# GpSimd's scatters and gathers written out, with the row numbers read in place

## The chip, the cores and the metric

The kernel runs on one core of one Trainium2 chip. The metric is the time of one execution on the device in microseconds (us), as the median of several runs; lower is better.

## The reference, cut to what matters

The program is one layer of a graph network with 1250 nodes of 768 numbers and 41250 edges, followed by a mixing layer and a feed-forward layer. Only the relational part touches the change:

```
seg  = edge_type * n + dst
agg  = segment_sum(x[src], seg, num_segments=N_REL * n)
cnt  = segment_sum(ones, seg, num_segments=N_REL * n)
mean = agg.reshape(N_REL, n, -1) / maximum(cnt, 1.0).reshape(N_REL, n, 1)
h1   = einsum('rni,rio->no', mean, W_rel) + x @ W_root + b_rgcn
...
deg  = segment_sum(ones, dst, num_segments=n) + 1.0
out  = segment_sum(xw[src] * norm[:, None], dst, num_segments=n)
```

The kernel uses that the mean and the product commute: it first forms `y[r] = x @ W_rel[r]` for all 34 relations (and two further matrices), and then sums, for each edge, the row `y[type, src]` divided by the count of (type, dst) into the row of `dst`.

## The kernel before, in words

**Order block.** VectorE sorts the edges by the tile of their target (10 tiles of 125 nodes). The result is `rec`, a view of the SBUF tile `records`: 125 partitions by 330 columns (EC), each with five numbers: the row of `y` to fetch, the source, the target in its tile, the type, and (field 4) the row of the table in HBM to which these four go.

**Relation block** (`relation_block`), from about 88 us on. TensorE works through 18 pairs of matrices; each pair gives 20 products (`rows_mm`, lines L142 to L145: 36 matmuls each), which ScalarE takes from PSUM into `ys` (L578) and SyncE stores to `y` in HBM (L549). SyncE loads the next matrix into `raw` (L552) behind the stores of each half pair; ScalarE and VectorE split it into a high part (L582) and a low part (L595). At the same time GpSimd **scatters** the records: 330 indirect DMAs (L684), one per column, of 125 rows of 16 bytes, to `scratch_table` in HBM. Ahead of each it copies the column into one of two small tiles `rcur` (L680), waits for its own copy, and scatters from there; the copy waits until the scatter two before has landed (`sct`).

After the first 8 pairs (COUNT_FROM) SyncE waits for all scatters and loads the sorted table back over `records` (L562, the view `table`: 128 partitions by blocks of 128 edges, four numbers each). From there on VectorE turns the table into one-hot matrices (L606 to L610), and TensorE multiplies them behind each product (`count_edges`, L654), which gives the counts. The first such product stands behind the first `rows_mm` of pair 8, and everything after it on TensorE is behind it in program order.

**Gather block** (`gather_block`), from about 2675 us on. The 344 blocks of 128 edges (NB) are taken two at a time, as 172 superblocks. GpSimd **gathers** the 128 rows of `y` of a block (393 KB, 128 rows of 3 KB) into one of eight tiles `yg` (L741); ahead of each it waits until the tile's former superblock has been summed (`mm`), copies 128 row numbers from `table` to a tile `row` (L738) and waits for that copy. TensorE, for a superblock: two transposes of the relations (L768), four small products (L776), and the sums (L788), which wait for the two gathers (`gl`). VectorE makes the selectors (L829, L832) and adds the sums to `acc` (L840, in tile `room`). `acc` itself is loaded by SyncE at the block's start (L729), with a bias behind it (L730), and the first add waits for both (`ld`).

All waits are on semaphores that the code counts by hand; no scheduler moves an instruction.

Of the kernel before, what the change touches and what calls it, by code (L numbers as in the profile page):

```python
# [13 lines left out]
U32 = mybir.dt.uint32  # L14
# [3 lines left out]
NT, T = 125, 10  # L18
# [3 lines left out]
EC = E // NT  # L22
R = 34
NREL = R + 2
EB = 128
G = 2
# [3 lines left out]
NB = NSB * G  # L30
# [10 lines left out]
FK = FF // 128  # L41
EPS = 1e-5
MAGIC = 12582912.0
COLS = [(0, 416), (416, 416), (832, 418)]


# [40 lines left out]
def _build(nc, a, out, scr, top):  # L87
# [7 lines left out]
    def sem(name):  # L95
        live.append(nc.alloc_semaphore(name=name))
        return live[-1]
# [7 lines left out]
    def sems(name, n):  # L105
        return [sem(f"{name}{i}") for i in range(n)]
# [252 lines left out]
    tab, tab_rows = scr["table"], scr["table"].rearrange("(q b) f -> q b f", q=EB)  # L359
# [8 lines left out]
    rec = records[0:NT, 0:EC * 5].rearrange("p (c f) -> p c f", f=5)  # L368
    table = records[:, 0:NBP * 4].rearrange("p (b f) -> p b f", f=4)
# [150 lines left out]
    def relation_block():  # L520
        with ExitStack() as ctx:  # L521
            sb = allocate(ctx)
            ys = [sb(f"ys{s}", [NT, D]) for s in range(2)]
            rcur = [sb(f"rcur{s}", [NT, 5]) for s in range(2)]
            cur = [sb(f"c_cur{s}", [EB, G, 4]) for s in range(2)]
            src = [sb(f"c_src{s}", [EB, G, N + R], F16) for s in range(2)]
            dst = [sb(f"c_dst{s}", [EB, G, NT], F16) for s in range(2)]
            deg, tmp = sb("deg", [NT, T]), sb("c_tmp", [NT, T])
            ld, hi, lo, mm, ev = (sem("rel_" + n) for n in ("loaded", "high", "low", "product", "taken"))
            yst, sct, cp = sems("y_stored", 2), sems("scattered", 2), sem("record_copied")  # L530
            tl, ch, hot, cm, fl, sq = (sem("cnt_" + n) for n in ("table_loaded", "chain", "onehot", "product", "added", "sqrt"))
            block = ctx.enter_context(nc.Block())
            weights = rel_weights
# [6 lines left out]
            @block.sync  # L540
            def _(sp):
                sp.dma_start(raw[:, :, :], weights[1]).then_inc(ld, 16)

                def pair(p, row, following):
                    for s in range(2):
                        for t in range(T):
                            n = s * T + t
                            sp.wait_ge(ev, p * PT + n + 1 + FREE)
                            sp.dma_start(row(n), ys[n % 2][:, :]).then_inc(yst[n % 2], 16)  # L549
                        if following is not None:  # L550
                            sp.wait_ge(lo, p * 2 + s + 1)
                            sp.dma_start(raw[:, :, :], following(s)).then_inc(ld, 16)  # L552

                def pairs(p0, p1):
                    with sp.Fori(p0, p1) as p:
                        pair(p, lambda n: yv[bass.ds(p * PT + n, 1)].rearrange("a p d -> (a p) d"),
                             lambda s: weights[bass.ds(p * 2 + s + 2, 1)].rearrange("a p k n -> (a p) k n"))

                pairs(0, COUNT_FROM)
                for s in range(2):  # L560
                    sp.wait_ge(sct[s], 16 * (EC // 2))
                sp.dma_start(table[:, :, :], tab_rows).then_inc(tl, 16)  # L562
                pairs(COUNT_FROM, PAIRS - 2)
                pair(PAIRS - 2, lambda n: yv[(PAIRS - 2) * PT + n],
                     lambda s: chunked((a["L0_gnn_W_root"], a["L0_mix_w_qkv"])[s]))
                pair(PAIRS - 1, lambda n: yv[(PAIRS - 1) * PT + n], None)
                for s in range(2):
                    sp.wait_ge(yst[s], 16 * (NREL * T // 2))
# [105 lines left out]

            @block.gpsimd
            def _(pool):
                def scatter(c, s, first):
                    if not first:
                        pool.wait_ge(sct[s], c * 16)
                    nc.gpsimd.tensor_copy(rcur[s][:, :].bitcast(U32),  # L680
                                          rec[:, bass.ds(c * 2 + s, 1), :].rearrange("p a f -> p (a f)").bitcast(U32)).then_inc(cp, 1)
                    pool.wait_ge(cp, c * 2 + s + 1)
                    pool.nop(nofuse=True)
                    pool.indirect_dma_start(out=tab, out_offset=bass.IndirectOffsetOnAxis(rcur[s][:, 4:5].bitcast(U32), 0),  # L684
                                            in_=rcur[s][:, 0:4], in_offset=None).then_inc(sct[s], 16)

                scatter(0, 0, True)
                scatter(0, 1, True)
                with pool.Fori(1, EC // 2) as c:
                    scatter(c, 0, False)  # L690
                    scatter(c, 1, False)
                for s in range(2):
                    pool.wait_ge(sct[s], 16 * (EC // 2))

    relation_block()
    xform.close()

# [4 lines left out]
    def gather_block():  # L702
        with ExitStack() as ctx:
            sb = allocate(ctx)
            SL = 4 * G
            PIECES = 8
            yg = [sb(f"yg{s}", [EB, D]) for s in range(SL)]
            row = [sb(f"row{s}", [EB, 1], U32) for s in range(SL)]
            cur = [sb(f"g_cur{s}", [EB, G, 4]) for s in range(4)]
            rel = sb("g_rel", [EB, NBP, R], F16)  # L710
            relt = [sb(f"g_relt{s}", [R, G, EB], F32R) for s in range(2)]
# [4 lines left out]
            iota32 = sb("iota32", [EB, NT])  # L716
            gl = sems("rows_gathered", SL)
            it = sem("gat_inverse_transposed")
            cp, ld, ch, hot, ip, trn, rt, vv, sl, mm, fl = (sem("gat_" + n) for n in (
                "row_copied", "loaded", "chain", "onehot", "inverse_parts", "transposed", "relation_rows", "weights",  # L720
                "selector", "product", "added"))
            block = ctx.enter_context(nc.Block())

# [7 lines left out]

            @block.gpsimd
            def _(pool):
                def fetch(i, s, first):

                    if not first:
                        pool.wait_ge(mm, (i - 1) * (SL // G) + s // G + 1)
                    nc.gpsimd.tensor_copy(row[s][:, :], table[:, bass.ds(i * SL + s, 1), 0:1].rearrange("p a f -> p (a f)").bitcast(U32)).then_inc(cp, 1)  # L738
                    pool.wait_ge(cp, i * SL + s + 1)
                    pool.nop(nofuse=True)  # L740
                    pool.indirect_dma_start(out=yg[s][:, :], out_offset=None, in_=y,  # L741
                                            in_offset=bass.IndirectOffsetOnAxis(row[s][:, :], 0)).then_inc(gl[s], 16)

                for s in range(SL):
                    fetch(0, s, True)
                with pool.Fori(1, NB // SL) as i:
                    for s in range(SL):
                        fetch(i, s, False)

            @block.scalar  # L750
            def _(act):
# [108 lines left out]
    with ExitStack() as ctx:  # L860
        sb = allocate(ctx)
# [227 lines left out]
    with ExitStack() as ctx:  # L1089
        sb = allocate(ctx)  # L1090
# [181 lines left out]
    def cols_block(tag, ah, al, weight, oc, bias_dram, sink, kc=KC, then=None):  # L1272

        with ExitStack() as ctx:
# [19 lines left out]
            def _(act):  # L1294
# [7 lines left out]
                for o in range(oc):  # L1302
                    if o + 2 < oc:
                        high(o + 2)
                    for c in range(3):
                        n = 3 * o + c
                        act.wait_ge(mm, n + 1)
                        sink(o, slice(COLS[c][0], COLS[c][0] + COLS[c][1]), psum[:, n % 8, 0:COLS[c][1]], bias[:, o:o + 1]).then_inc(ev, 1)

# [227 lines left out]
    with ExitStack() as ctx:  # L1537
        sb = allocate(ctx)
# [94 lines left out]
    with ExitStack() as ctx:  # L1633
        sb = allocate(ctx)
        fh, fl2 = sb("f_high", [128, FK, N], F32R), sb("f_low", [128, FK, N], F32R)
        with ExitStack() as c2:
# [3 lines left out]
            f = room[0][:, 0:FK * N].rearrange("p (k n) -> p k n", k=FK)  # L1640
# [40 lines left out]
```

## Time and profile before

| | us |
|---|---|
| median of three runs (4546.91 to 4549.38) | 4547.12 |
| span of the profiled execution | 4551.4 |
| TensorE busy in that span | 3971.0 |
| GpSimd busy in that span | 947.2 |
| relation block up to the first count | 88 to 1213 |
| gather block | 2675 to 3405 |

The profiled execution has no time of its own beside its span; the span lies 4.3 us above the median of the runs. In the page a digit string shows the busy share in tenths of 40 equal slices, each 114 us long. "A <- B" in a list of waits means that A sat idle until B ended.

### The profile page before, as it was taken

To read this page: it belongs to the slowest core of one execution; us is meant where nothing else is said; L and a number is where in the kernel's file an instruction comes from. 1 tells how busy PE (TensorE), PEld (TensorE's weight loads), DVE (VectorE), ACT (ScalarE), POOL (GpSimd) and SP (SyncE) were. 2 spreads that over 40 slices of the span, in tenths; PEclk is the share of its full clock that TensorE was granted. 3 is DMA by queue.
4 is the path that set the end of the run, shared out by engine and by line. 5 is a ranking of instruction groups with operands and counts; after the bars stand their busy time and mean duration, and the time that the engine had idled before them with its cause. 6 is when DMAs were issued, how large, how long until landed. Compare 5 with 4: busy or idle time off the path is not lost. (4 is left out here: it accounts for less than half of the span.)

```text
span 4551.4 us, 59127 instructions
## 1 busy us (share of the span) xinstructions
PE 3971.0 (87%) x21016; PEld 3531.5 (78%) x21016; DVE 1659.5 (36%) x3189; ACT 763.3 (17%) x1129; POOL 947.2 (21%) x1363
## 2 busy tenths in 40 slices
PE   3999999997399999999999969999989773889746
PEld 3999999997399999999999955454549663787635
DVE  6000000000245454545454214444443486314353
ACT  3111111111011111111111111111112110022201
POOL 1444444444300000000000025555540000000000
PEclk9999999998699999999999979999999885899967
DMA  3333333332122222222222236676751022111212
GB/s 96 101 87 103 103 102 101 86 103 86 25 89 77 93 73 92 75 93 74 93 73 95 78 110 190 197 202 198 202 173 42 3 72 80 56 39 43 58 43 92
DMA packets 147800, 432.09 MB, mean 95 GB/s; under 512 B 24274, under 2 KB 31561, under 8 KB 147679
## 3 DMA queue, kind: packets, MB, share of 16 engines
q1 hardware_dynamic: 109599, 294.27, 19.9%
q0 software_dynamic: 38080, 136.33, 11.4%
q8 instruction: 60, 0.98, 0.1%
q14 instruction: 61, 0.50, 0.0%
HBM read 275.17 MB, written 155.01 MB: 95 GB/s over the span
## 5 line engine op out<-in xcount | busy, mean ns | idle before, releaser
L142 PE MATMUL psum<-r_wh,ath 128*125 128x384 f32 x4320 | 1487.2, 344 | 3.5 <-PEq L646 3.5
L143 PE MATMUL psum<-r_wl,ath 128*125 128x384 f32 x4320 | 1459.5, 338 | 0.0
L145 PE MATMUL psum<-r_wh,atl 128*125 128x384 f32 x4320 | 1108.3, 338 | 0.0
L142 PEld LDWEIGHTS psum<-r_wh,ath 128*125 128x125 f32 x4320 | 802.4, 186 | 12.4 <-PEq L646 3.7
L143 PEld LDWEIGHTS psum<-r_wl,ath 128*125 128x125 f32 x4320 | 800.9, 185 | 0.1
L145 PEld LDWEIGHTS psum<-r_wh,atl 128*125 128x125 f32 x4320 | 780.3, 186 | 0.1
L578 ACT ACTIVATE ys<-psum 125x768 f32<-125x768 f32 x360 | 291.8, 811 | 1961.6 <-PE psum L145 1944.2
L788 PE MATMUL psum<-yg,g_sel 128*125 128x384 f32 x1376 | 524.2, 511 | 24.4 <-DMA yg<-scratch_y,row 19.8
L684 POOL DMA_INDIRECT scratch_table<-rcur x330 | 447.7, 1357 | 296.5 <-POOL rcur L680 275.2
L595 DVE TENSOR_TENSOR r_wl<-r_raw,r_wh 128x4608 fp32r<-128x4608 f32 x35 | 173.6, 4961 | 902.8 <-ACT r_wh L582 900.4
L618 DVE TENSOR_TENSOR count<-count,psum 125x1284 f32 x180 | 268.3, 1491 | 572.5 <-PE psum L654 572.5
L788 PEld LDWEIGHTS psum<-yg,g_sel 128*125 128x125 f32 x1376 | 234.8, 188 | 220.0 <-DMA yg<-scratch_y,row 104.4
L738 POOL COPY row<-records 128x1 uint32 (+1 forms) x344 | 79.8, 232 | 1496.6 <-POOLq L521 1471.7
L741 POOL DMA_INDIRECT yg<-scratch_y,row x344 | 333.1, 968 | 275.4 <-POOL row L738 223.4
L654 PE MATMUL psum<-c_src,c_dst 128*125 128x428 f16 x1080 | 226.8, 345 | 106.0 <-DVE c_src L610 106.0
L840 DVE TENSOR_TENSOR room<-room,psum 125x768 f32 x172 | 164.1, 954 | 364.2 <-PE psum L788 363.5
L654 PEld LDWEIGHTS psum<-c_src,c_dst 128*125 128x125 f16 x1080 | 146.5, 136 | 146.8 <-DVE c_src L610 106.4
L608 DVE TENSOR_SCALAR c_src<-iota,c_cur 128x1250 f16<-128x1250 f16 x362 | 197.3, 545 | 6.4
L582 ACT ACTIVATE r_wh<-r_raw 128x4608 fp32r<-128x4608 f32 x35 | 141.9, 4055 | 192.3 <-DMA r_raw<-in_L_gnn_W_rel 182.6
L758 ACT ACTIVATE g_inv<-inv_parts 34x252 fp32r x174 | 72.1, 414 | 599.3 <-PE psum L768 599.1
L680 POOL COPY rcur<-records 125x5 uint32 (+1 forms) x330 | 82.3, 250 | 374.1 <-DMA scratch_table<-rcur 289.6
L776 PE MATMUL psum<-g_inv,g_relt 34*128 34x126 f32 x696 | 116.2, 288 | 23.8 <-DVE g_sel L832 23.1
(343 smaller groups left out, 3480.0 us busy)
## 6 DMA issues: line engine op xcount, KB each, us to landing
scratch_y<-ys SPq DMA_DIRECT2D x360, 375.0 KB
r_raw<-in_L_gnn_W_rel SPq DMA_DIRECT2D x34, 2304.0 KB, 11.8
room<-scratch_y SPq DMA_DIRECT2D x2, 3750.0 KB
yg<-scratch_y,row POOLq DMA_INDIRECT x344, 4.3
scratch_table<-rcur POOLq DMA_INDIRECT x330, 5.1
xs<-in_x SPq DMA_DIRECT2D x5, 750.0 KB
room<-in_x SPq DMA_DIRECT2D x10, 375.0 KB
scratch_x<-room SPq DMA_DIRECT2D x10, 375.0 KB
```

What stands on the lines that cost most here:

```text
L142: nc.tensor.matmul(o, lh, rh, start=start, stop=False)
L143: nc.tensor.matmul(o, lh, rl, start=False, stop=False)
L145: last = nc.tensor.matmul(o, ll, rh, start=False, stop=stop)
L578: nc.scalar.activation(halves(ys[n % 2][:, :]), wide(n % 2), ACT.Copy).then_inc(ev, 1)
L595: return nc.vector.tensor_tensor(wl[s][:, :, :], raw[:, :, :], wh[s][:, :, :].bitcast(F32), ALU.subtract)
L608: nc.vector.tensor_scalar(src[s][:, g, 0:N], iota16[:, :], cur[s][:, g, 1:2], None, ALU.is_equal)
L618: nc.vector.tensor_tensor(o, o, psum[0:NT, 4:7, 0:CB], ALU.add).then_inc(fl, 1)
L654: last = nc.tensor.matmul(psum[0:NT, 4 + i, 0:CB], dst[s][:, g, :], src[s][:, g, i * CB:(i + 1) * CB], start=(g == 0), stop=(g == G - 1))
L684: pool.indirect_dma_start(out=tab, out_offset=bass.IndirectOffsetOnAxis(rcur[s][:, 4:5].bitcast(U32), 0), in_=rcur[s][:, 0:4], in_offset=N ...
L741: pool.indirect_dma_start(out=yg[s][:, :], out_offset=None, in_=y, in_offset=bass.IndirectOffsetOnAxis(row[s][:, :], 0)).then_inc(gl[s], 16)
L788: last = nc.tensor.matmul(psum[0:NT, 2 * s + h, 0:HALF], sel[q][:, g, :], yg[slot][:, h * HALF:(h + 1) * HALF], start=(g == 0), stop=(g == ...
L840: nc.vector.tensor_tensor(o, o, wide(s), ALU.add).then_inc(fl, 1)
```

## The change

The two small tiles `rcur` and the eight tiles `row` go, and with them the copies, GpSimd's wait for its own copy and the `nop` behind it. Each indirect DMA reads its row numbers in place, from a column of `rec` or of `table`, and the scatter also its data. The two loops of GpSimd are written out: 330 and 344 instructions in a row, with constant waits. The scatters go round over 8 semaphores in place of 2, so that a scatter waits for the one eight before; a gather's wait for its tile (`mm`) is the same as before. SyncE's wait ahead of the table's load is for 8 semaphores in place of 2.

```diff
+SCATTERS = 8
...
-            yst, sct, cp = sems("y_stored", 2), sems("scattered", 2), sem("record_copied")
+            yst, sct = sems("y_stored", 2), sems("scattered", SCATTERS)
...
-                for s in range(2):
-                    sp.wait_ge(sct[s], 16 * (EC // 2))
+                for s in range(SCATTERS):
+                    sp.wait_ge(sct[s], 16 * len(range(s, EC, SCATTERS)))
...
-                def scatter(c, s, first):
-                    if not first:
-                        pool.wait_ge(sct[s], c * 16)
-                    nc.gpsimd.tensor_copy(rcur[s][:, :].bitcast(U32),
-                                          rec[:, bass.ds(c * 2 + s, 1), :].rearrange("p a f -> p (a f)").bitcast(U32)).then_inc(cp, 1)
-                    pool.wait_ge(cp, c * 2 + s + 1)
-                    pool.nop(nofuse=True)
-                    pool.indirect_dma_start(out=tab, out_offset=bass.IndirectOffsetOnAxis(rcur[s][:, 4:5].bitcast(U32), 0),
-                                            in_=rcur[s][:, 0:4], in_offset=None).then_inc(sct[s], 16)
...
+                for c in range(EC):
+                    s = c % SCATTERS
+                    if c >= SCATTERS:
+                        pool.wait_ge(sct[s], 16 * (c // SCATTERS))
+                    pool.indirect_dma_start(out=tab, out_offset=bass.IndirectOffsetOnAxis(rec[:, c, 4:5].bitcast(U32), 0),
+                                            in_=rec[:, c, 0:4], in_offset=None).then_inc(sct[s], 16)
...
-                    if not first:
-                        pool.wait_ge(mm, (i - 1) * (SL // G) + s // G + 1)
-                    nc.gpsimd.tensor_copy(row[s][:, :], table[:, bass.ds(i * SL + s, 1), 0:1].rearrange("p a f -> p (a f)").bitcast(U32)).then_inc(cp, 1)
-                    pool.wait_ge(cp, i * SL + s + 1)
-                    pool.nop(nofuse=True)
...
+                for b in range(NB):
+                    s = b % SL
+                    if b >= SL:
+                        pool.wait_ge(mm, (b - SL) // G + 1)
                     pool.indirect_dma_start(out=yg[s][:, :], out_offset=None, in_=y,
-                                            in_offset=bass.IndirectOffsetOnAxis(row[s][:, :], 0)).then_inc(gl[s], 16)
+                                            in_offset=bass.IndirectOffsetOnAxis(table[:, b, 0:1].bitcast(U32), 0)).then_inc(gl[s], 16)
```

GpSimd's program of before, at the scatters: the two ahead of the loop and the loop's body (`scratch_table` is the table in HBM, `scattered0` and `scattered1` the semaphores `sct`).

```order
17 L680 COPY rcur<-records 125x5
18 L684 DMA scratch_table<-rcur 46336x4 [waits record_copied]
19 L680 COPY rcur<-records 125x5
20 L684 DMA scratch_table<-rcur 46336x4 [waits record_copied]
21 L689 UNCONDITIONAL_BRANCH
22 L689 ISA
23 L680 ISA [waits scattered0]
24 L680 COPY rcur<-records 125x5
25 L682 REGISTER_ALU
26 L684 DMA scratch_table<-rcur 46336x4 [waits record_copied]
```

The same place in the changed program:

```order
17 L681 DMA scratch_table<-records 46336x4 x8
18 L681 DMA scratch_table<-records 46336x4 [waits scattered0]
19 L681 DMA scratch_table<-records 46336x4 [waits scattered1]
20 L681 DMA scratch_table<-records 46336x4 [waits scattered2]
21 L681 DMA scratch_table<-records 46336x4 [waits scattered3]
```

Between two scatters nothing is left but a wait for the scatter eight before; the data and the row numbers come from `records` itself.

GpSimd's program of before, at the gathers: the last two ahead of the loop and the start of its body (`gat_product` is `mm`).

```order
49 L738 COPY row<-records 128x1
50 L741 DMA yg<-scratch_y,row 128x768 [waits gat_row_copied]
51 L746 UNCONDITIONAL_BRANCH
52 L746 ISA
53 L738 ISA [waits gat_product]
54 L738 COPY row<-records 128x1
55 L739 REGISTER_ALU
56 L741 DMA yg<-scratch_y,row 128x768 [waits gat_row_copied]
```

And the whole of the changed program's gathers:

```order
342 L728 DMA yg<-scratch_y,records 128x768 x8
343 L728 DMA yg<-scratch_y,records 128x768 [waits gat_product] x336
```

The copies, the register operations of the loop and the wait for the copy are gone; the order of the gathers and what each waits for stand as they were. On the other engines nothing moves but the wait ahead of the table's load.

## Rows read from the trace of the kernel before

**Rows 1.** The page: busy time of each engine, and TensorE's busy tenths.

```profile
PE 3971.0 (87%) x21016; PEld 3531.5 (78%) x21016; DVE 1659.5 (36%) x3189; ACT 763.3 (17%) x1129; POOL 947.2 (21%) x1363
...
PE   3999999997399999999999969999989773889746
```

**Rows 2.** The list of waits: total us, times, longest us.

```profile
POOL rcur L680 <- DMA scratch_table<-rcur: 289.6, 139, 5.1
...
POOL yg L741 <- POOL row L738: 223.4, 287, 0.9
...
DVE c_cur L606 <- DMA records<-scratch_table: 151.1, 1, 151.1
...
PE psum L654 <- DVE c_src L610: 106.0, 1, 106.0
```

**Rows 3.** Timeline around the first count: start, us, instruction [idle before <- releaser].

```profile
1101.79 0.42 SPq L552 DMA_DIRECT2D r_raw<-in_L_gnn_W_rel  x1
...
1106.08 0.52 PE L145 MATMUL psum<-r_wh,atl 128*125 128x384 f32 x2
...
1113.10 4.04 ACT L582 ACTIVATE r_wh<-r_raw 128x4608 fp32r<-128x4608 f32 x1 [5.57 <-DMA r_raw<-in_L_gnn_W_rel]
...
1203.00 1.20 POOL L684 DMA_INDIRECT scratch_table<-rcur  x1 [0.87 <-POOL rcur L680]
1205.67 0.37 SPq L562 DMA_DIRECT2D records<-scratch_table  x1
...
1210.77 0.17 DVE L606 COPY c_cur<-records 128x8 f32<-128x8 f32 x1 [151.07 <-DMA records<-scratch_table]
...
1212.64 2.40 PE L654 MATMUL psum<-c_src,c_dst 128*125 128x428 f16 x6 [106.04 <-DVE c_src L610]
```

**Rows 4.** The scatters, line L684: ns min/median/max, first and last start, landing.

```profile
L684 POOL DMA_INDIRECT scratch_table<-rcur x330: 1202/1206/5899, 88.7 to 1203.0; - x165
...
DMA to landing us min/median/max: 2.5/5.1/10.5
```

**Rows 5.** Timeline of VectorE and GpSimd during one split of a matrix.

```profile
1054.74 4.96 DVE L595 TENSOR_TENSOR r_wl<-r_raw,r_wh 128x4608 fp32r<-128x4608 f32 x1 [58.55 <-ACT r_wh L582]
1055.18 5.60 POOL L684 DMA_INDIRECT scratch_table<-rcur  x1 [0.87 <-POOL rcur L680]
...
1060.78 0.20 POOL L680 COPY rcur<-records 125x5 uint32 x1
```

**Rows 6.** Timeline of TensorE's weight loads: the transposes that begin three superblocks.

```profile
2734.87 0.11 PEld L768 LDWEIGHTS psum<-identh,g_rel 128*34 x2 [0.55 <-issue]
...
2759.93 0.11 PEld L768 LDWEIGHTS psum<-identh,g_rel 128*34 x2 [0.55 <-issue]
...
3390.39 0.11 PEld L768 LDWEIGHTS psum<-identh,g_rel 128*34 x2 [0.55 <-issue]
```

**Rows 7.** Timeline of GpSimd: two gathers that follow each other.

```profile
2736.07 0.97 POOL L741 DMA_INDIRECT yg<-scratch_y,row  x1 [0.78 <-POOL row L738]
...
2738.02 0.97 POOL L741 DMA_INDIRECT yg<-scratch_y,row  x1 [0.78 <-POOL row L738]
```

**Rows 8.** The gathers, line L741: landing.

```profile
DMA to landing us min/median/max: 3.7/4.3/8.1
```

**Rows 9.** Stretches: us, busy of PE, PEld, DVE, ACT, POOL; PEclk, DMA share, GB/s.

```profile
2712.00:2729.00 17.00, 0.24 (x1) 0.25 (x2) 0.77 (x3) 0.00 (x0) 0.48 (x1) 0.50 0.36 133
...
2735.00:3394.00 659.00, 635.38 (x2365) 335.13 (x2364) 277.76 (x676) 114.57 (x336) 385.87 (x664) 1.00 0.69 198
```

**Rows 10.** Timeline of SyncE and VectorE at the gather block's start.

```profile
2675.87 0.28 SPq L729 DMA_DIRECT2D room<-scratch_y  x1
...
2681.53 13.44 DVE L823 TENSOR_TENSOR g_rel<-records,iota 128x1530 f16<-128x1530 f32 x8
...
2727.81 0.17 DVE L829 COPY g_cur<-records 128x8 f32 x1 [31.14 <-DMA g_bias<-in_L_gnn_b_rgcn]
```

**Rows 11.** Groups of the stretch 88 to 214 us: busy us, mean ns, idle before.

```profile
L142 PE MATMUL psum<-r_wh,ath 128*125 128x384 f32 x237 | 80.8, 341 | 3.5 <-PEq L646 3.5
```

More of the change, by code:

```diff
@@ L523, in relation_block @@
             ys = [sb(f"ys{s}", [NT, D]) for s in range(2)]
-            rcur = [sb(f"rcur{s}", [NT, 5]) for s in range(2)]
             cur = [sb(f"c_cur{s}", [EB, G, 4]) for s in range(2)]
@@ L676, in _ @@
             def _(pool):
-                def scatter(c, s, first):
-                    if not first:
-                        pool.wait_ge(sct[s], c * 16)
-                    nc.gpsimd.tensor_copy(rcur[s][:, :].bitcast(U32),
-                                          rec[:, bass.ds(c * 2 + s, 1), :].rearrange("p a f -> p (a f)").bitcast(U32)).then_inc(cp, 1)
-                    pool.wait_ge(cp, c * 2 + s + 1)
-                    pool.nop(nofuse=True)
-                    pool.indirect_dma_start(out=tab, out_offset=bass.IndirectOffsetOnAxis(rcur[s][:, 4:5].bitcast(U32), 0),
-                                            in_=rcur[s][:, 0:4], in_offset=None).then_inc(sct[s], 16)
[L687 to L693, printed above, removed]
+                for c in range(EC):
[4 more added lines that the diff above has]
+                                            in_=rec[:, c, 0:4], in_offset=None).then_inc(sct[s], 16)
+                for s in range(SCATTERS):
+                    pool.wait_ge(sct[s], 16 * len(range(s, EC, SCATTERS)))
     relation_block()
@@ L707, in gather_block @@
             yg = [sb(f"yg{s}", [EB, D]) for s in range(SL)]
-            row = [sb(f"row{s}", [EB, 1], U32) for s in range(SL)]
             cur = [sb(f"g_cur{s}", [EB, G, 4]) for s in range(4)]
@@ L718, in gather_block @@
             it = sem("gat_inverse_transposed")
-            cp, ld, ch, hot, ip, trn, rt, vv, sl, mm, fl = (sem("gat_" + n) for n in (
-                "row_copied", "loaded", "chain", "onehot", "inverse_parts", "transposed", "relation_rows", "weights",
+            ld, ch, hot, ip, trn, rt, vv, sl, mm, fl = (sem("gat_" + n) for n in (
+                "loaded", "chain", "onehot", "inverse_parts", "transposed", "relation_rows", "weights",
                 "selector", "product", "added"))
@@ L733, in _ @@
             def _(pool):
-                def fetch(i, s, first):
-                    if not first:
-                        pool.wait_ge(mm, (i - 1) * (SL // G) + s // G + 1)
-                    nc.gpsimd.tensor_copy(row[s][:, :], table[:, bass.ds(i * SL + s, 1), 0:1].rearrange("p a f -> p (a f)").bitcast(U32)).then_inc(cp, 1)
-                    pool.wait_ge(cp, i * SL + s + 1)
-                    pool.nop(nofuse=True)
-                    pool.indirect_dma_start(out=yg[s][:, :], out_offset=None, in_=y,
-                                            in_offset=bass.IndirectOffsetOnAxis(row[s][:, :], 0)).then_inc(gl[s], 16)
[L744 to L748, printed above, removed]
+                for b in range(NB):
+                    s = b % SL
+                    if b >= SL:
+                        pool.wait_ge(mm, (b - SL) // G + 1)
+                    pool.indirect_dma_start(out=yg[s][:, :], out_offset=None, in_=y,
+                                            in_offset=bass.IndirectOffsetOnAxis(table[:, b, 0:1].bitcast(U32), 0)).then_inc(gl[s], 16)
             @block.scalar
```

## The prediction

> **What bounds the kernel now.** I read the page first. TensorE is busy for 3971.0 of 4551.4 us and in most slices at nine tenths or more, while GpSimd is busy for 947.2 us [rows 1]. So GpSimd can cost time only where TensorE waits for what it moves. The digit string has one dip within the relation block, a 3 in the eleventh slice, and the list of waits names it: once, for 106.0 us, TensorE waits for the first one-hot matrices, and behind that VectorE waits 151.1 us for the table [rows 2].
>
> The timeline shows what is late there. TensorE ends the first product of pair 8 at 1106.6. The last scatter is issued at 1203.0, the table's load at 1205.67, VectorE has the table at 1210.77, and TensorE counts from 1212.64 [rows 3]. So the scatters end that wait. They run from 88.7 to 1203.0 [rows 4], which is 1114.3/329 = 3.39 us each, though one keeps GpSimd busy for 1.21 us only [rows 4]. The rest is the copy (0.20), the wait for it (0.87) [rows 5] and the wait until the scatter two before has landed, 289.6 us in all [rows 2].
>
> The second place is the gather block. From 2734.87 to 2759.93 TensorE goes through seven superblocks without a wait, at 3.58 us each. Those begin a stretch of 168 that ends at 3390.39, at 655.5/168 = 3.902 us each [rows 6]. GpSimd starts a gather every 1.95 us there (2736.07 to 2738.02), two per superblock, so 3.90: its own cycle of 0.97 for the gather and 0.98 for copy and wait [rows 7]. TensorE looks busy for 635 of 659 us in this stretch [rows 9], since a matmul that waits in the pipeline hides part of the wait; the period tells more than the busy share. GpSimd's pace sets it. Of the wait for the copy, 223.4 us stand in the list [rows 2].
>
> **The change part by part.** *Scatters.* The copy (0.20) and the wait for it (0.87) go, and eight scatters may be under way in place of two. What lies between two scatters without a copy no row shows. From below it is nothing: copies start the moment the DMA ahead of them ends (1055.18 + 5.60 = 1060.78, [rows 5]). From above it is the whole of today's 1.07. I take 0.05, by the copy's start, which is the nearest row of an instruction that needs nothing from the one ahead. The landing doesn't bind: at 1.26 us each, eight take 10.1, against a landing of 5.1 in the median and 10.5 at most [rows 4]. To this comes VectorE: the scatter that meets the 4.96 us of a split lasts 5.60 in place of 1.21 [rows 5], and some seven splits fall in. So the scatters take 330 x 1.26 + 7 x 4.4 = 447 us, and with the upper bound 330 x 2.28 + 11 x 4.4 = 801. They end between 535 and 890. Both are well ahead of 1101.8, so the unknown gap costs nothing here; the cover is pair 0 to 7 of the matmuls. It would be gone at (1101.8 - 88.7 - 70)/330 = 2.9 us per scatter or more.
>
> What is late next is the load of the table itself. SyncE issues it in program order behind the stores of pair 7 and the load of the next matrix, at 1101.79 + 0.42 [rows 3], so at about 1102.3. That matrix (2304 KB) is there at 1113.10 [rows 3]; the table alone lands 5.1 us after its issue (1205.67 to 1210.77). The table is there at 1113.1 at the least, if the two overlap fully, and at 1113.1 + 5.1 = 1118.2 at the most. At the pace of the matrix (2304 KB in 11.3 us) its 724 KB are 3.6 us, less what is fixed in these 11.3; I take 1116.5. VectorE's one-hot matrices take 1212.64 - 1210.77 = 1.9, so TensorE counts from 1118.4 (1115.0 to 1120.1). **First term: 1212.64 - 1118.4 = 94.2 us (92.5 to 97.6).** Behind the load stand only the stores of pair 8, which come later anyway. The wait that is left, 1106.6 to 1118.4, is not worth more than its 11.8 us.
>
> *Gathers.* The copy and its wait go (0.98 of 1.95 us). Between two gathers the gap is again unknown: from nothing to today's 0.98. A superblock then costs GpSimd between 1.94 and 3.90 us. At 0.05, it is 2.04, below TensorE's 3.58, and it stays below up to a gap of 3.58/2 - 0.97 = 0.82. If only the copy went and the whole 0.78 stayed, the pace would be 3.50, still under TensorE's. So TensorE becomes the bound: 168 x 3.58 = 601.4 in place of 655.5. **Second term: 54.1 us.** A tile is refilled once its superblock is summed and is needed three superblocks later, 10.7 us, against 2.0 us of issue and a landing of 4.3, 8.1 at most [rows 8]. The DMA engines are at 0.69 of their time at 198 GB/s [rows 9]; at 3.58 they come to 0.69 x 3.90/3.58 = 0.75.
>
> A rule of the Trainium skill speaks against the change, and can be left out of the sum. DMA: Bandwidth & Descriptors (Anatomy of one DMA, the GpSimd path) fits a DMA of this path as about 2.0 us fixed plus its bytes at 436 GB/s. As a pace, that is an estimate of 2.9 us for a gather of 393 KB, 998 us for the 344, and the block would be slower than now. The trace has a gather every 1.95 us and a landing of 4.3 [rows 7, 8], so the fixed part is delay, not pace, and by the rows the sum stands.
>
> *The gather block's start.* GpSimd is held while VectorE runs eight operations from 2681.53 to 2694.97, and VectorE's first add waits for `acc` and the bias until 2727.81, loads that SyncE issued at 2675.87 [rows 10]. More gathers now start ahead of the 13 us, but no more than twelve in all before that add, as now. Between 2712 and 2729, with hardly a gather left to issue, the DMA engines are busy for 0.36 of their time [rows 9], which is what 5.8 of 16 engines would give. The load is bound by a few engines, and these have the same bytes to move up to 2728 in either order. I take 0; it could be -5 to +8.
>
> The same page of the Trainium skill (Why a DMA increments its semaphore by 16) says that a DMA runs on the largest number up to 16 that divides both slow sizes, which for 125 partitions is 5. The trace's 5.8 agrees with it. Without it, a load spread over all 16 might come earlier once the gathers lie elsewhere, and up to 23 us would be to be had.
>
> *Written out.* 330 and 344 instructions run once each instead of a loop. TensorE runs its first pair, 88 to 214 us, as straight code: 237 matmuls of one line alone, of 341 ns each, and with one wait of 3.5 us in all [rows 11]. GpSimd needs one instruction per microsecond, so I take 0.
>
> **Sum.** 94.2 + 54.1 = 148.3 us, against a span of 4551.4: 4403.1. The span stands 4.3 us above the median of the runs, 4547.1, so the median comes to **4398.8 us**. A measurement of this kernel tells a change from none at about 0.2%, 9 us.
>
> **The rivals.** *The gap stays (0.10).* The 0.98 us between two gathers is GpSimd's own turn-round from one indirect DMA to the next, and the copy only lay in it. Then the gathers keep 1.95 us and give nothing, the scatters run at 2.28 and give their 94.2 all the same: 4547.1 - 94.2 = 4452.9. For it: the gap is so constant (0.87, 0.78). Against it: GpSimd starts its copies at once. The Trainium skill's page Perfetto Trace Analysis (DMA Instruction, SWDGE) says that such an instruction has no start mark of its own and that its record ends with the last descriptor, so work may hide ahead of the record; no row here shows it.
>
> *The transfers bind the gathers (0.12).* At 220 GB/s landings grow and TensorE waits now and then: between 3.58 and 3.90 us, for 4402 to 4450. Against it are the three quarters of the time of the DMA engines, for it that an average hides the slowest of sixteen.
>
> *The start gets shorter (0.07).* `acc` comes earlier, up to 15 us: 4384 to 4394.
>
> *The scatters stay late (0.04).* With eight under way the landing grows to 24 us, 8 x 3; only the gathers help: 4547.1 - 54.1 = 4493. Today's maximum of 10.5 speaks against it.
>
> *Slower: instruction supply (0.04).* Each indirect DMA, run once from straight code, waits for p us for its fetch. A gather then takes 0.97 + p, a scatter 1.21 + p. Up to p of about 1.7 the scatters are hidden; the gathers lose 344 x (0.97 + p - 1.95), and the whole is slower from 344 x (p - 0.98) > 94 + 9, so from p = 1.28 on. At p = 2, near the shortest landing of 2.5 [rows 4], gathers cost +351. The scatters end at 88.7 + 330 x 3.21 + 50 = 1198, some 5 us sooner than now: 4547 + 351 - 5 = 4893. TensorE's straight code [rows 11] speaks against it.
>
> *Nothing changes (0.03).* The index read in place takes as long as copy and wait did, 1 us more per DMA, and scatters still wait for landings: 4547.
>
> **How the numbers follow.** The likeliest case, both terms in full, has 0.60: 4398.8, with 4389 to 4409 as its own range. The range of 4386 to 4455 takes in the partly bound gathers, the gap that stays and half of the shorter start; outside are the three last rivals and some of the start. Faster: 0.60 + 0.10 + 0.12 + 0.07 + 0.04 = 0.93. Slower 0.04, same 0.03.
>
> **What would show it.** In the profile after, no copies on GpSimd; scatters of 1.2 us that end by 535 to 890 us; the wait of TensorE at L654 at 12 us instead of 106; superblocks every 3.58 us to the end, TensorE not waiting for `yg`, and GpSimd waiting for TensorE's sums instead; the add's wait until some 52 us into the block as before. I am wrong if the gathers still start 1.9 us apart, if scatters reach past 1100 us, if TensorE waits for `yg` while GpSimd is ahead, or if splits on ScalarE wait longer for `raw` while the scatters are dense.

## The result and the profile after

The changed kernel takes 4406.03 us in the median of four runs (4403.68 to 4406.97), against 4547.01 for the kernel before (4546.48 to 4549.38): a ratio of 0.9687, with a 95% interval of 0.9675 to 0.9699. The forecast was 4398.8 with a range of 4386 to 4455. The time is in the range, and in the likeliest case's own (4389 to 4409), 7.2 us above the forecast.

The page of the changed kernel answers to [rows 1]: GpSimd is busy for 184 us less, TensorE for 29 us less, and the 3 in the eleventh slice has gone.

```profile
PE 3941.7 (89%) x21016; PEld 3543.5 (80%) x21016; DVE 1663.1 (38%) x3189; ACT 762.2 (17%) x1129; POOL 763.6 (17%) x689
...
PE   2999999999999999999999959999989572989746
POOL 1888840000000000000000025555520000000000
```

The scatters' line (ns min/median/max, first and last start, landing), as in [rows 4]: they now end at 610 us.

```profile
L681 POOL DMA_INDIRECT scratch_table<-records x330: 1182/1187/5267, 88.9 to 609.1; - x165
...
DMA to landing us min/median/max: 2.4/4.8/10.2
```

The timeline around the first count, as in [rows 3]. The table's load (L562) stands behind the matrix's and lands at 1118.6; TensorE waits 10.2 us where it waited 106.0.

```profile
1105.43 0.42 SPq L552 DMA_DIRECT2D r_raw<-in_L_gnn_W_rel  x1
1106.32 0.82 SPq L562 DMA_DIRECT2D records<-scratch_table  x1
...
1118.60 0.17 DVE L606 COPY c_cur<-records 128x8 f32<-128x8 f32 x1 [55.14 <-DMA records<-scratch_table]
...
1120.48 2.40 PE L654 MATMUL psum<-c_src,c_dst 128*125 128x428 f16 x6 [10.23 <-DVE c_src L610]
```

TensorE's weight loads in the gather block: the transposes that begin the fourth and the last superblock, as in [rows 6].

```profile
2644.05 0.13 PEld L749 LDWEIGHTS psum<-identh,g_rel 128*34 x2 [1.08 <-issue]
...
3245.61 0.11 PEld L749 LDWEIGHTS psum<-identh,g_rel 128*34 x2 [0.55 <-issue]
```

That is 601.56/168 = 3.581 us per superblock, against 3.902. GpSimd's timeline at the start of the block, as in [rows 7] and [rows 10]: 0.30 us between two gathers, one gather held for 14.29 us, and later a wait for TensorE's sums (L769) in every superblock.

```profile
2587.01 0.95 POOL L728 DMA_INDIRECT yg<-scratch_y,records  x1 [0.30 <-issue]
2588.27 14.29 POOL L728 DMA_INDIRECT yg<-scratch_y,records  x1 [0.30 <-issue]
2602.86 0.95 POOL L728 DMA_INDIRECT yg<-scratch_y,records  x1 [0.30 <-issue]
...
2655.25 0.94 POOL L728 DMA_INDIRECT yg<-scratch_y,records  x1 [1.39 <-PE psum L769]
2656.50 0.94 POOL L728 DMA_INDIRECT yg<-scratch_y,records  x1 [0.30 <-issue]
```

Two stretches, with the columns of [rows 9]: while the add waits for `acc`, and in the steady part, where TensorE is busy throughout and the DMA engines are at 0.73.

```profile
2620.00:2636.00 16.00, 0.00 (x0) 0.00 (x0) 0.00 (x0) 0.00 (x0) 0.00 (x0) 0.50 0.30 115
2650.00:3246.00 596.00, 596.00 (x2333) 341.06 (x2331) 276.60 (x665) 113.02 (x332) 310.05 (x329) 1.00 0.73 218
```

The ledger of the two spans (4551.4 and 4405.0, 146.4 apart), worked out from such rows of both traces: TensorE comes to the first count 3.6 us later; its wait there is 95.8 us shorter; the rest of the relation block 1.2 shorter; the start of the gather block, up to the fourth superblock, 2.6 longer; the 168 superblocks 54.0 shorter; what follows 1.6 shorter.

### The profile page after: what moved, and what is told of

Same layout as the page of the kernel before. It is cut to its first block and busy times, and to the rows that moved or that the text cites. A ratio compares the mean times of both kernels' runs of the same rounds, so it can differ in the third digit from the quotient of the medians.

```text
span 4405.0 us, 55711 instructions
## 1 busy us (share of the span) xinstructions
PE 3941.7 (89%) x21016; PEld 3543.5 (80%) x21016; DVE 1663.1 (38%) x3189; ACT 762.2 (17%) x1129; POOL 763.6 (17%) x689
## 5 line engine op out<-in xcount | busy, mean ns | idle before, releaser
L728 POOL DMA_INDIRECT yg<-scratch_y,records x344 | 338.3, 983 | 2288.9 <-POOLq L522 1973.0
L769 PE MATMUL psum<-yg,g_sel 128*125 128x384 f32 x1376 | 493.7, 502 | 0.3 <-issue 0.3
L681 POOL DMA_INDIRECT scratch_table<-records x330 | 421.1, 1276 | 185.6 <-issue 185.2
L769 PEld LDWEIGHTS psum<-yg,g_sel 128*125 128x125 f32 x1376 | 246.0, 189 | 153.5 <-issue 3.8
L654 PE MATMUL psum<-c_src,c_dst 128*125 128x428 f16 x1080 | 226.6, 345 | 10.2 <-DVE c_src L610 10.2
L757 PEld LDWEIGHTS psum<-g_inv,g_relt 34*128 34x128 f32 x696 | 91.6, 189 | 44.8 <-DVE g_sel L813 26.0
L813 DVE SCALAR_TENSOR_TENSOR g_sel<-iota,g_cur,psum 128x125 f32<-128x125 f32 x348 | 104.4, 342 | 21.2
```

What stands on the lines that cost most here:

```text
L654: last = nc.tensor.matmul(psum[0:NT, 4 + i, 0:CB], dst[s][:, g, :], src[s][:, g, i * CB:(i + 1) * CB], start=(g == 0), stop=(g == G - 1))
L757: last = nc.tensor.matmul(psum[:, 6 + s, g * EB:g * EB + NT + 1], relt[s][:, g, :], inv[s][:, part, :], start=(part == 0), stop=(part == 1))
L769: last = nc.tensor.matmul(psum[0:NT, 2 * s + h, 0:HALF], sel[q][:, g, :], yg[slot][:, h * HALF:(h + 1) * HALF], start=(g == 0), stop=(g == ...
```

## The experiments

Each is timed against the kernel before on its own chip. There were three such chips, on which the kernel before took 4548.6, 4546.3 and 4546.5 us. "Over" or "under the changed kernel" means against 4406.03 us, which is from another chip, unless a run beside it is named. Each half of the change by itself comes first.

**Scatters only.** The changed kernel with GpSimd's gathers as before:

```diff
-                for b in range(NB):
-                    s = b % SL
...
+                for s in range(SL):
+                    fetch(0, s, True)
+                with pool.Fori(1, NB // SL) as i:
+                    for s in range(SL):
+                        fetch(i, s, False)
```

> The scatters as in the changed kernel, the gathers as before (loop, copy, wait). If the two gains are separate and add up, as the two traces read, this gives the scatters' part alone: in the traces the first count moved from 1212.6 to 1120.4, so about 92 us, 4455 us, with a gather every 1.95 us and a superblock every 3.90. The rival, that the gain hangs on one common cause (less copying on GpSimd in all), would leave the two parts unequal to their sum: this kernel then lands more than 5 us away from 4455.

Measured: 4457.86 us (4454.96 to 4459.42), ratio 0.9798 [0.9781, 0.9814].

**Gathers only.** The kernel before with the changed kernel's gathers.

> The gathers as in the changed kernel, the scatters as before. If the parts add up: the 168 superblocks fall from 3.90 to 3.58 us, 54 us, and the wait of 106 us ahead of the first count stays, so about 4493 us. It also tells where the 2.6 us went that the start of the gather block lost: if they come from the gathers' earlier start, they are here too (the add's wait for acc near 33 us, not 31).

Measured: 4495.20 us (4492.94 to 4496.74), ratio 0.9883 [0.9867, 0.9900]. Against 4548.6 on that chip the halves give 90.7 and 53.4 us, together 144.1, and the whole gives 141.0 on its own chip. The runs of one kernel lie 3 to 8 us apart, so within that the halves add, and neither is seen to hang on the other. VectorE's wait for `acc` answers the question on the 2.6 us too: it is 33.0 us here and in the changed kernel, and 31.1 with the scatters only and before, so the loss at the start goes with the gathers.

**Written out, with the copies.** This was to show that the copies are the cost, and it showed the opposite:

```diff
+            rcur = [sb(f"rcur{s}", [NT, 5]) for s in range(SCATTERS)]
...
+                    nc.gpsimd.tensor_copy(rcur[s][:, :].bitcast(U32), rec[:, c, :].bitcast(U32)).then_inc(cp, 1)
+                    pool.wait_ge(cp, c + 1)
-                    pool.indirect_dma_start(out=tab, out_offset=bass.IndirectOffsetOnAxis(rec[:, c, 4:5].bitcast(U32), 0),
-                                            in_=rec[:, c, 0:4], in_offset=None).then_inc(sct[s], 16)
+                    pool.indirect_dma_start(out=tab, out_offset=bass.IndirectOffsetOnAxis(rcur[s][:, 4:5].bitcast(U32), 0),
+                                            in_=rcur[s][:, 0:4], in_offset=None).then_inc(sct[s], 16)
...
+                    nc.gpsimd.tensor_copy(row[s][:, :], table[:, b, 0:1].bitcast(U32)).then_inc(cp, 1)
+                    pool.wait_ge(cp, b + 1)
...
-                                            in_offset=bass.IndirectOffsetOnAxis(table[:, b, 0:1].bitcast(U32), 0)).then_inc(gl[s], 16)
+                                            in_offset=bass.IndirectOffsetOnAxis(row[s][:, :], 0)).then_inc(gl[s], 16)
```

> Everything written out with constants and with eight scatters under way, but the copies and the waits for them are back (eight tiles rcur and row). If the copy and its wait are what sets the gathers' pace, a gather starts every 1.9 us as before, a superblock takes 3.8 to 3.9, and the gathers give 0 to 10 us; the scatters go at about 2.3 us each, end near 880 us, well ahead of the table's load, and give their 92: about 4450 us. The rival says that the loop's register operations were the cost; then this kernel is near the changed one, 4406 us.

Measured: 4403.56 us (4400.57 to 4404.01), ratio 0.9678 [0.9662, 0.9694]: as fast as the changed kernel, with every copy and every wait for a copy back in place. Its GpSimd timeline tells why: behind the copy there is a gap of 0.27 us, and not 0.78 as in [rows 7].

```profile
3000.86 0.18 POOL L732 COPY row<-records 128x1 uint32<-128x1 uint32 x1 [0.72 <-PE psum L775]
3001.31 0.96 POOL L734 DMA_INDIRECT yg<-scratch_y,row  x1 [0.27 <-POOL row L732]
3002.28 0.19 POOL L732 COPY row<-records 128x1 uint32<-128x1 uint32 x1
3002.75 0.97 POOL L734 DMA_INDIRECT yg<-scratch_y,row  x1 [0.27 <-POOL row L732]
```

A gather could start every 0.19 + 0.27 + 0.97 = 1.43 us here, two in 2.9 us, so GpSimd has to wait for TensorE (0.72). My expectation had left out that this kernel drops the loops, and with them also the `nop` behind each wait for a copy.

**The nop.** The same kernel, with the nop back:

```diff
                     pool.wait_ge(cp, c + 1)
+                    pool.nop(nofuse=True)
...
                     pool.wait_ge(cp, b + 1)
+                    pool.nop(nofuse=True)
```

> The kernel of e3 (written out, with copies, eight under way) and again the nop behind each wait for a copy, as the kernel before has it. In e3 the gap from copy to DMA was 0.27 to 0.30 us, in the kernel before 0.78 to 0.87, and it was 0.78 there also in the first four gathers, which have constant waits and no register operation. So the theory is that the nop costs the 0.5 us: then a gather starts every 1.9 us, a superblock takes 3.8 to 3.9, about 4455 us, 50 more than e3. The rival, the loop's register operations, gives no change: 4404 us.

Measured: 4459.68 us (4457.84 to 4463.06), ratio 0.9812 [0.9795, 0.9828], 54.1 us over the same kernel without the nop, run beside it on the same chip (4405.60, below). Its timeline has the old gap and the old pace, though its scatters and gathers have neither a loop nor a loop's register operations:

```profile
2999.42 0.97 POOL L736 DMA_INDIRECT yg<-scratch_y,row  x1 [0.78 <-POOL row L733]
3000.40 0.19 POOL L733 COPY row<-records 128x1 uint32<-128x1 uint32 x1
3001.37 0.97 POOL L736 DMA_INDIRECT yg<-scratch_y,row  x1 [0.78 <-POOL row L733]
```

So the nop costs 0.5 us each time, and in the gather block that 0.5 us is the whole gain. With it GpSimd sets the pace at 3.89 us per superblock, without it TensorE does at 3.58. What the scatters gain is there with the nop too: the last one starts at 901.8 us, 2.47 us each, ahead of the table's load. The nop was taken away in written-out code only; a loop without it was not tried.

**Two scatters under way.** The changed kernel with one number changed:

```diff
-SCATTERS = 8
+SCATTERS = 2
```

> The changed kernel with SCATTERS = 2. A scatter starts when the one two before has landed, 5.1 us after its start, so two take about 5.2 us: 2.6 each, the last one near 990 us, still ahead of the table's load at 1105. So the gain of the scatters doesn't hang on the eight semaphores: 4404 to 4406 us. If the dense scatters are what delays the loads of the matrices (13.5 us instead of 12.0 from issue to use), these loads are back near 12 us here and the 3 us lost between 150 and 600 us with them. The rival, that landings bind (3 us or more per scatter), gives an end after 1105 and 10 to 60 us more, 4415 to 4465.

Measured: 4426.87 us (4424.27 to 4432.42), ratio 0.9736 [0.9720, 0.9752], some 21 us over the changed kernel. My estimate of 5.2 us for two was wrong, and the rival, that landings bind, holds. Its scatters, GpSimd's waits for them, and four scatters in a row:

```profile
L681 POOL DMA_INDIRECT scratch_table<-records x330: 1182/1187/5860, 88.0 to 1130.9; - x165
...
POOL scratch_table L681 <- DMA scratch_table<-records: 533.8, 157, 6.1
...
PE psum L654 <- DVE c_src L610: 32.2, 1, 32.2
...
704.10 1.19 POOL L681 DMA_INDIRECT scratch_table<-records  x1 [3.02 <-DMA scratch_table<-records]
705.60 1.19 POOL L681 DMA_INDIRECT scratch_table<-records  x1 [0.30 <-issue]
710.86 1.19 POOL L681 DMA_INDIRECT scratch_table<-records  x1 [4.07 <-DMA scratch_table<-records]
712.35 1.18 POOL L681 DMA_INDIRECT scratch_table<-records  x1 [0.30 <-issue]
```

That is 1042.9/329 = 3.17 us per scatter, against 3.39 before. Without copy, nop and loop, but with two under way, only 0.2 us per scatter goes. The scatters fall into pairs, the second right behind the first, and then GpSimd waits for the landing of the first. The median landing of 5.3 us would give 2.65 per scatter, so it is too low a price for this wait. The last scatter starts some 26 us after SyncE could have loaded the table.

**Three under way.** SCATTERS = 3.

> The changed kernel with SCATTERS = 3: a scatter every 1.7 us instead of 1.5, the last one near 680 us. If delays of the matrices' loads grow with the density of scatters, the loads take a little less than the 13.5 us, and the time is 0 to 2 us under 4406; by itself it is the check that the number of semaphores hardly matters.

Measured: 4405.09 us (4400.95 to 4405.75), ratio 0.9687 [0.9674, 0.9700], the changed kernel's time. The last scatter starts at 831 (2.26 us each) and not near 680, since the landing was priced too low here too; 831 is early enough.

**The kernel before, with six under way.** Loop, copies and nops stay; only the number of `rcur` tiles and semaphores grows.

```diff
-            rcur = [sb(f"rcur{s}", [NT, 5]) for s in range(2)]
+            rcur = [sb(f"rcur{s}", [NT, 5]) for s in range(SCATTERS)]
...
-                with pool.Fori(1, EC // 2) as c:
-                    scatter(c, 0, False)
-                    scatter(c, 1, False)
+                with pool.Fori(1, EC // SCATTERS) as c:
+                    for s in range(SCATTERS):
+                        scatter(c, s, False)
```

> The kernel before, loop, copies and nop kept, with six tiles rcur and six semaphores instead of two for the scatters. Nothing is read in place. If the number of scatters under way is what brings the scatters' part of the gain, a scatter takes 2.3 us, the last one starts near 900, and the first count moves up as in the changed kernel: 4455 to 4458 us. The rival, that reading in place is needed for it, leaves 4530 to 4547.

Measured: 4458.53 us (4456.32 to 4461.88), ratio 0.9809 [0.9792, 0.9825]: 88 us of the scatters' 91, with nothing read in place and the nop in its place. The row:

```profile
L685 POOL DMA_INDIRECT scratch_table<-rcur x330: 1198/1203/5886, 88.4 to 901.7; - x165
```

**The changed kernel and the copies, side by side.** The changed kernel and that of the third experiment once more, on the chip of the nop's experiment and of the last one.

> The changed kernel itself, on the same chip as e9 and e14, to compare with: 4403 to 4407 us.

> The kernel of e3 again, beside the changed kernel on one chip. If reading in place is worth nothing once there is no nop and eight are under way, the two are within 0.1%; if the less dense scatters (1.7 us in place of 1.5) spare the matrices' loads, this one is 1 to 3 us the faster.

Measured: 4406.06 (4400.98 to 4407.71) and 4405.60 us (4402.90 to 4408.50). The ratios are 0.9690 [0.9674, 0.9706] and 0.9689 [0.9673, 0.9705]. Reading in place is worth nothing that this measurement can tell. The 1 to 3 us by which less dense scatters might have made the second kernel faster don't come out either.

**The table early.** The wait that is left ahead of the first count:

```diff
-                pairs(0, COUNT_FROM)
+                pairs(0, 6)
                 for s in range(SCATTERS):
                     sp.wait_ge(sct[s], 16 * len(range(s, EC, SCATTERS)))
                 sp.dma_start(table[:, :, :], tab_rows).then_inc(tl, 16)
-                pairs(COUNT_FROM, PAIRS - 2)
+                pairs(6, PAIRS - 2)
```

> The changed kernel, with the wait for the scatters and the table's load moved from behind pair 7 to behind pair 5 (about 850 us; the scatters end at 610). If the wait that is left ahead of the first count (10.2 us) is the table's load queued behind the matrix's, it goes, and with it the half clock behind it (some 3 us): 10 to 13 us less, about 4394 us. The rival, that VectorE's one-hot matrices or something else is late there, leaves 4406.

Measured: 4392.47 us (4390.97 to 4394.86), ratio 0.9663 [0.9650, 0.9677]. The wait has left the list. The kernel is 13.6 us under the changed kernel, and 12.6 under the one with three under way, which ran on the same chip; 10 to 13 were expected. The same two stretches of the changed kernel and of this one (columns of [rows 9]) show what the wait cost, its own length and the clock behind it:

```profile
1103.00:1116.00 13.00, 7.24 (x42) 6.92 (x40) 0.00 (x0) 1.62 (x2) 0.00 (x0) 0.97 0.71 260
1116.00:1130.00 14.00, 9.52 (x41) 8.87 (x42) 6.74 (x22) 4.04 (x1) 0.00 (x0) 0.66 0.11 39
```

```profile
1103.00:1116.00 13.00, 13.00 (x77) 12.69 (x75) 3.28 (x8) 1.59 (x3) 0.00 (x0) 1.00 0.63 223
1116.00:1130.00 14.00, 14.00 (x81) 13.50 (x80) 6.57 (x16) 5.14 (x3) 0.00 (x0) 1.00 0.23 73
```

Behind the wait the granted clock is 0.66 in the mean of the second stretch, between its levels of 1.2 and 2.4 GHz; without it, it is 1.00 throughout.

**acc cut in two.**

```diff
-                sp.dma_start(acc[:, :, :], tiled(y[R * N:(R + 1) * N, :])).then_inc(ld, 16)
-                sp.dma_start(bias[:, :], spread(a["L0_gnn_b_rgcn"], NT)).then_inc(ld, 16)
+                for p0, p1 in ((0, 112), (112, NT)):
+                    sp.dma_start(acc[p0:p1, :, :], tiled(y[R * N:(R + 1) * N, :])[p0:p1, :, :]).then_inc(ld, 16)
+                for p0, p1 in ((0, 112), (112, NT)):
+                    sp.dma_start(bias[p0:p1, :], spread(a["L0_gnn_b_rgcn"], p1 - p0)).then_inc(ld, 16)
...
-                dve.wait_ge(ld, 32)
+                dve.wait_ge(ld, 64)
```

> The changed kernel, with the loads of acc and of the bias each cut in two, partitions 0 to 111 and 112 to 124. If the load of 125 partitions goes over few engines (read from the DMA share of 0.36 in its last stretch), the first part now goes over all sixteen and the add's wait of 33 us falls to 5 to 15 us; TensorE's wait of 25.6 us shrinks by as much: 15 to 25 us less, 4381 to 4391 us. The rival, that the memory or the gathers bind the load, leaves 4403 to 4409.

Measured: 4377.94 us (4373.35 to 4378.45), ratio 0.9626 [0.9613, 0.9639], 28 us under the changed kernel, more than the 15 to 25 expected. The wait of VectorE in the changed kernel and here:

```profile
DVE g_cur L810 <- DMA g_bias<-in_L_gnn_b_rgcn: 33.0, 1, 33.0
```

```profile
DVE g_cur L812 <- DMA g_bias<-in_L_gnn_b_rgcn: 7.5, 1, 7.5
```

The same bytes beside the same gathers are there 25 us sooner once the partitions are 112 and 13 and not 125. While VectorE holds GpSimd, no new gather is issued and the load is nearly alone; the DMA engines' share in that stretch, in the changed kernel and here (columns of [rows 9]):

```profile
2594.00:2602.00 8.00, 0.03 (x1) 0.06 (x1) 7.93 (x8) 0.00 (x0) 8.00 (x1) 0.50 0.32 125
```

```profile
2593.00:2601.00 8.00, 0.00 (x0) 0.00 (x0) 7.99 (x6) 0.00 (x0) 8.00 (x1) 0.50 1.02 269
```

With 125 partitions about a third of the engines' time is used, and with the load cut all of it, at more than twice the GB/s. So the load was bound by the few engines that it was spread over.

**All three.**

> The last three together: table early, acc and bias cut, three scatters under way. If the waits are independent, the gains add: 10 to 13 and 15 to 25 and 0 to 2, so 4368 to 4381 us, faster than both kernels. If a shorter start of the gather block only moves the wait to the gathers, it is less than the sum of the parts.

Measured: 4364.46 us (4362.72 to 4366.66), ratio 0.9599 [0.9586, 0.9612], the fastest of all, 41.6 us under the changed kernel. The table early and the cut load give 13.6 and 28.1, together 41.7, and three under way gives nothing clear of the scatter: they add.

## Why the prediction was right, and where it was not

*What bounds.* Right: both places, and both waits. GpSimd's chain ended the wait ahead of the first count, and its pace set the superblocks'. Changed one at a time they give 91 and 53 us.

*First term, 94.2 us (92.5 to 97.6).* TensorE counts from 1120.5 in place of 1212.6, which is 92.2 us, just under the term's own range. The wait that is left was put at 11.8 us and is 10.2. The table is there at 1118.6 where 1116.5 was taken, but everything there is shifted, and from the matrix's load on the table takes 13.2 us in place of 14.7. What the term left out is the other side: TensorE comes to that point 3.6 us later than before (1110.2 in place of 1106.6). Half of this is there by the first matrix's load behind the stores of pair 0 (156.3 us against 154.5), and is no doing of the change: the gathers-only kernel, whose scatters are those of before, issues it at 156.1, and the kernel written out with two under way at 154.1. The other half comes later. The loads of the matrices take 12.5 us from issue to use, in the mean of eight, against 11.8. That TensorE has a slack of about half a microsecond there is an estimate from single loads: one of 12.31 us delays nothing behind it, one of 13.49 delays the next by 1.2 us. In the stretch 150 to 600 us it is busy for 448.84 of 450 us, and before for all 450. My last sign of being wrong, that splits wait longer for `raw` while the scatters are dense, did show, then: the longest such wait of ScalarE was 6.4 us and is 7.8. The prediction put this at nothing, and the writing out of the loops too. But the dense scatters, which I named as the cause in three expectations, are not what decides. These are the rows of that stretch (columns of [rows 9]) for the kernel before with six under way, and for the one with copies and nop, written out; both have a scatter every 2.47 us in the mean:

```profile
150.00:600.00 450.00, 450.00 (x2567) 449.96 (x2566) 34.71 (x7) 85.34 (x78) 285.53 (x366) 1.00 0.37 100
```

```profile
150.00:600.00 450.00, 449.03 (x2556) 447.78 (x2555) 34.71 (x7) 85.10 (x78) 283.96 (x366) 1.00 0.37 99
```

The first has loads of 12.0 us and loses nothing, the second has loads of 12.5 us and loses 1.0. All three kernels whose scatters loop show 450.00 (before, gathers only, six under way), and all those with the scatters written out 448.7 to 449.7, with two under way as with eight. So in these profiles, one or two of each kernel, TensorE's loss goes with scatters that are written out, and not with their density. What causes it was not tried and stays open. The fetch of the code is one candidate, but the page of the changed kernel counts only 5 packets more in a queue for instructions (q14, 66 against 61), while all of the eight loads are later than before. The whole effect is 1 to 2 us.

*"The copy (0.20) and the wait for it (0.87) go".* This step of the prediction failed in its reasons, though the sum held. That wait was taken for the price of copying, and the nop behind it, which the change names, was given no price. Of the 0.98 us between two gathers the copy was 0.19, the handing over from one GpSimd instruction to the next 0.27 to 0.30, which stays in the changed kernel too, and the nop 0.5. The gap that I took for 0.05 is 0.30. For the gathers it came to the same, because TensorE is the bound from a gap of 0.82 down. For the scatters it also did, but by another way: what binds them is the landing with two under way, and dropping copy, nop and loop without more semaphores gave about 68 us of the 91 (4548.6 - 4426.9, less the gathers' 53.4). The two prices that I bounded from both sides (0 to 1.07, 0 to 0.98) did hold the 0.30, and anywhere up to 0.82 the time is the same. That is why the times were right: the bounds were sound, and the reason given for them was not needed.

*Second term, 54.1 us.* 54.0 measured. TensorE became the bound at 3.58 us, the DMA engines came to 0.73 where 0.75 was worked out, and no wait for `yg` is left. Taken as a pace, the fixed 2 us of a GpSimd DMA would have made it slower; the trace has a gather of 0.95 us and 0.30 between, with a landing of 4.5, so these 2 us are delay, as the rows before had it.

*The start of the gather block, 0 (-5 to +8).* Measured: 2.6 us longer. VectorE's wait for `acc` grew from 31 to 33 us. The reason given, a few engines with the same bytes to move, was right, as the cut load shows. By the Trainium skill's rule (DMA: Bandwidth & Descriptors, Why a DMA increments its semaphore by 16), the largest number up to 16 that divides the sizes, it is 5 engines for 125 partitions and 16 for 112. The trace agrees: the DMA share of 0.30 during the wait is 4.8 engines of 16, and with the load cut the share is 1.02. The 5.8 read in the prediction was from a stretch that begins right behind a gather. The prediction used this as a reason why nothing would be won there, and put at up to 23 us what a load over all 16 would give; it did not turn this into a change. The cut load gave 28.

*GpSimd held by VectorE.* The first gather that met the eight operations of 13.44 us took 14.29, and was done 0.97 us after their end (2601.59 to 2602.56). This cost nothing here, since VectorE waited for `acc` until 2636.32. The Trainium skill has such a lock in SBUF — State Buffer (SBUF: two separate sides): a VectorE instruction with two inputs in SBUF and a GpSimd instruction that reads SBUF exclude each other, and whichever starts first has the shared port for its whole length. The trace agrees that GpSimd is held; it was held over eight such instructions and not over one.

*The sum.* 146.4 us lie between the spans, where 148.3 were forecast. That it comes so near is in part luck: the first term is 2.0 us short and the start 2.6, and against them stand 1.2 and 1.6 us in parts of the program that the change does not touch. The medians are 141.0 apart. The rest is the step from span to median: I carried over the 4.3 us by which the profiled span of before exceeded the median, but the span of after is 1.0 us under its median. A single profile differs from the median by some us either way.

*The rivals.* The gap that stays, the bound by transfers, the shorter start, late scatters, straight code and no change: none came. The one on late scatters needed a landing of 24 us for eight. With two under way landings do bind, at 5.3 us in the median, and the scatters reach 1130.9.

## What to carry to other kernels

When a gap stands behind an instruction, don't put it down to what the list names as releaser: the nop left no row, and here it was 0.5 us of 0.98. Change one thing at a time before the change is explained by its name; here the version that did not read in place was as fast.

For the chain of small scatters the number under way decided first. Median landing over number gives too fast a pace: 2.65 us for two where 3.17 were measured, and 4.9/3 = 1.63 for three where 2.26 were. Leave room for the slow landings. And where a load ends a wait and the DMA share shows that few engines carry it, as the 0.30 did here, try it as two DMAs; 112 and 13 partitions in place of 125 gave 28 us.

## What the runs showed of the hardware

- A nop between the wait for a copy and an indirect DMA on GpSimd costs 0.5 us (0.78 against 0.27 us from copy to DMA). Over 344 gathers it cost this kernel 54 us.
- GpSimd starts an indirect DMA 0.30 us after the end of the one ahead, with no wait between them or with a wait for a semaphore that is already there.
- A scatter of 125 rows of 16 bytes took 1.19 us of GpSimd; with two under way, 3.17 us each, with three 2.26, with eight 1.58 (520.2/329).
- A load of 125 partitions (3.75 MB, beside gathers) was there 25 us later than the same load cut into 112 and 13, at a DMA share of 0.32 against 1.02.
- With GpSimd's scatters written out, loads of 2.3 MB beside them took 0.2 to 0.8 us more than the 11.8 of before; with a loop of the same pace as one of these, it was 0.15. The lowest of the former and the latter hardly differ, and the cause is open.
